# The setup of a two-branch attention kernel: a word fill of ones, the order of the sync queue's first transfers, and one signal per buffer

### Which function is being tuned?

```python
xn = _layernorm(x)
x  = x + attn(xn) + ffn(xn)

# branch one: 16 heads of width 8, causal
scores = einsum('bhqd,bhkd->bhqk', q, k) / 8 ** 0.5 ; softmax ; @ v ; @ Wm + bm

# branch two: 16 heads of width 64, 32 of them rotary, keys and values from a latent of 16
q = concat([q_nope, rope(q_rope)]) ; k = concat([kv, rope(k_rope)])
att = where(tril, q @ k / 8, -inf) ; softmax ; @ v ; @ Wo
# then a mixture of 8 experts, two of them taken for each row, and a shared one
```

### Which lines change?

The ones are written as 4-byte words that hold two of them each, so a fill has half as many elements. The fills of buffer 0 stay at the head of VectorE's stream, and those of buffer 1 move behind `prep_kk(0)`. On the sync queue `stack_b(0)` moves ahead of the mask's rows; the rows of buffer 0 follow it, then the two reads of batch 0, and then the rows of buffer 1. The rows of each buffer get a semaphore of their own (d_ms), and `max_two` waits for that of its buffer.

```diff
+TWO_ONES = struct.unpack("f", struct.pack("I", 0x3F803F80))[0]
...
+        d_ms = [sem(f"d_ms{i}") for i in range(2)]
...
-                w.wait_ge(d_mk, 96)
+                w.wait_ge(d_ms[s], 32)
...
-                for i in range(2):
-                    for r in (32, 96):
-                        e.memset(ksA[i][r:r + 32], 1.0).then_inc(s_k1, 1)
+                setup_ones(0)
+
+            def setup_ones(i):
+                for r in (32, 96):
+                    e.memset(ksA[i][r:r + 32].bitcast(F32), TWO_ONES).then_inc(s_k1, 1)
...
             prep_kk(0)
+            setup_ones(1)
...
+            def mask_rows(s):
+                w.wait_ge(s_mk, 1)
+                e.dma_start(qsB[s][48:64].bitcast(F32), bc(same[0:16].bitcast(F32), H)).then_inc(d_ms[s], 16)
+                e.dma_start(qsB[s][114:128].bitcast(F32), bc(same[18:32].bitcast(F32), H)).then_inc(d_ms[s], 16)
...
             stack_a(0)
-            w.wait_ge(s_mk, 1)
-            for s in range(2):
-                e.dma_start(qsB[s][48:64].bitcast(F32), bc(same[0:16].bitcast(F32), H)).then_inc(d_mk, 16)
-                e.dma_start(qsB[s][114:128].bitcast(F32), bc(same[18:32].bitcast(F32), H)).then_inc(d_mk, 16)
-            stacks_b(0)
+            stack_b(0)
+            mask_rows(0)
+            read_b(0, 0)
+            read_b(0, 1)
+            mask_rows(1)
             w.wait_ge(s_ksi, 1)
```

More of the change, by code:

```diff
@@ L1 @@
 from contextlib import ExitStack
+import struct
 import numpy as np
```

### What does the profiler show before the change?

One profiled execution on the slowest core, in us unless ns is written; L12 is line 12 of the kernel. 1 busy time (PEld: TensorE's weight loads), 2 busy tenths in 40 slices (PEclk: granted clock), 3 DMA queues, 4 the chain that ended last, 5 costly groups with the idle time before them and its releaser, 6 DMA issues.

```text
span 1447.2 us, 40077 instructions
## 1 busy us (share of the span) xinstructions
PE 1332.3 (92%) x16484; PEld 939.5 (65%) x16484; DVE 1137.8 (79%) x2298; ACT 850.8 (59%) x1329; POOL 709.6 (49%) x800
## 2 busy tenths in 40 slices
PE   3588899999999999999999999999989999999986
PEld 2455566676776667676666767667666766666654
DVE  6765697888978788897879798897969888787623
ACT  1035566666665667666666666666656665666562
POOL 4343446545545555554454654545555454555112
PEclk9568999999999999999999999999999999999998
DMA  5745444355545434454554434544533554454100
GB/s 143 148 112 120 112 114 112 79 124 124 125 113 129 116 99 101 112 131 106 124 123 118 118 76 124 127 116 111 135 99 77 123 127 112 114 130 111 23 2 15
DMA packets 139993, 156.43 MB, mean 108 GB/s; under 512 B 32896, under 2 KB 126756, under 8 KB 133668
## 3 DMA queue, kind: packets, MB, share of 16 engines
q1 hardware_dynamic: 139812, 153.87, 45.4%
HBM read 83.10 MB, written 67.11 MB: 104 GB/s over the span
## 4 chain that ended last, share of the span: by engine, by line
PE 61%; DVE 26%; issue 8%; ACT 2%; DMA 1%; SPq 1%; POOL 0%; DVEq 0%; POOLq 0%
PE ps L222 21%; PE psm L222 15%; PE pse L222 11%; DVE R L763 10%; PE psv L222 8%; PE ps L349 2%; DVE rt L834 2%; DVE tc_ L727 1%; PE ps L415 1%; DVE ts_ L728 1%; DVE ts_ L729 1%; DVE xs L703 1%; DVE th L886 1%; DVE pB L718 1%; DVE vA L736 1%
## 5 line engine op out<-in xcount | busy, mean ns | idle before, releaser
L763 DVE TRANSPOSE_TENSOR_REDUCE R<-psm 128x32 f32<-128x1024 f32 x384 | 478.4, 1246 | 200.0 <-PE psm L222 198.0
L1137 ACT ACTIVATE PT<-pse 128x1024 f32<-128x1024 f32 x384 | 393.6, 1025 | 326.3 <-PE pse L222 326.2
L222 PE MATMUL pse<-qsB,ks 128*128 128x512 f32 (+1 forms) x768 | 217.6, 419 | 2.0 <-ACT pse L1141 1.3
L1289 POOL TENSOR_TENSOR sm<-sm,half 128x2 f32<-128x2 f32 x32 | 23.0, 718 | 351.5 <-DVE sm L678 351.5
L222 PE MATMUL psm<-qsB,ksm 128*128 128x256 f32 (+1 forms) x640 | 142.5, 338 | 46.8 <-DVE R L763 32.9
L222 PEld LDWEIGHTS psm<-qsB,ksm 128*128 128x128 f32 x640 | 96.3, 196 | 78.3 <-DVE R L763 56.3
L1141 ACT ACTIVATE pse<-maskb 128x512 f32<-128x512 bf16 x256 | 143.4, 592 | 4.1
L222 PEld LDWEIGHTS pse<-qsB,ks 128*128 128x128 f32 (+1 forms) x768 | 104.8, 195 | 33.1 <-ACT pse L1141 14.2
L1151 ACT ACTIVATE OT<-psv 128x512 f32<-128x512 f32 x128 | 76.1, 595 | 78.7 <-PE psv L222 78.7
L1325 POOL TENSOR_TENSOR tc_<-tc_,ts_ 128x512 f32<-128x512 f32 x64 | 81.9, 1280 | 68.3 <-DVE ts_ L729 68.3
L222 PE MATMUL psv<-PT,vA 128*9 128x128 f32 x3072 | 101.4, 279 | 12.4 <-issue 10.6
(11 more groups left out here) (196 smaller groups left out, 2803.9 us busy)
## 6 DMA issues: line engine op xcount, KB each, us to landing
scrB<-pB SPq DMA_DIRECT2D x64, 768.0 KB, 5.6
qsB<-scrB SPq DMA_DIRECT2D x128, 384.0 KB
scrA<-pA SPq DMA_DIRECT2D x128, 96.0 KB, 2.3
qsA<-scrA SPq DMA_DIRECT2D x128, 64.0 KB
ksA<-scrA SPq DMA_DIRECT2D x128, 64.0 KB
xs<-in_x SPq DMA_DIRECT2D x16, 256.0 KB, 2.8
qsA<-scrA SPq DMA_DIRECT2D x128, 32.0 KB
ksA<-scrA SPq DMA_DIRECT2D x128, 32.0 KB
```

The source lines that it names most:

```text
L222: return e.matmul(o, l, r, start=start, stop=stop, skip_group_check=True)
L763: e.tensor_reduce(red, MX[:].rearrange("p i (c q) -> p (i c) q", q=32), AX.X, ALU.max, apply_transpose=True).then_inc(s_mr, 1)
L1137: e.activation(PT[g % 4], EX[:], ACT.Exp, scale=(8.0 ** -0.5, 0.125)[br]).then_inc(s_pt, 1)
L1289: e.tensor_tensor(sm[:, 1, c], sm[:, 0, c], half[:, 0:2], ALU.pow).then_inc(s_pw1, 1)
```

### What were the times without the change?

| | |
|---|---|
| time of the runs | 1451.46 us median, 3 runs (1438.32 to 1458.58) |
| the profiled execution | 1449.03 us, of which the span from first to last instruction is 1447.2 us |
| mean granted TensorE clock in it | 0.948 |
| busy shares of the span | PE 92%, DVE 79%, ACT 59%, POOL 49% |

### What was predicted before the run?

The loop was taken as bound by TensorE, the gain lying in the setup: 10.4 us at max_two(0, 0), so 1449.03 - 10.4 = 1438.6 us, or 1441.1 by the median. Forecast 1440, range 1428 to 1452.

### Faster or slower?

The edit saved 0.81% of the run time.

The changed kernel takes 1436.55 us (median of 20 runs, 1425.05 to 1452.41); the one before, with 20 runs beside them, 1446.16 us: 9.6 us less by the medians. The ratio is 0.9919, with a 95% interval of 0.9892 to 0.9947, which is 11.7 us, between 7.7 and 15.6. The gain is under the 2% that counts as a change here, and its interval lies clear of no change. The profiled execution has a span of 1434.6 us, 12.6 under that of before.

A forecast was written before the change was run, and what follows sets the result against it.

The forecast's parts named there:

- The fills: Head of VectorE: a fill of 1024 elements takes 0.91 us, so statistics start at 4.20, 6.2 us earlier.
- The gap that was kept at 0.48 us: Head of VectorE: the issue time before each fill was taken to stay at 0.48 us.
- The end taken for the two moved fills beside GpSimd, 0: Behind prep_kk(0): the two moved fills slow GpSimd's pB by 0 us; the other bound was 1.8.
- The order: Sync queue: scrB at 29.7, then buffer 0's rows, then the reads; buffer 1's rows behind cost the reads nothing.
- the sum: Bytes before branch two: scrB to 35.4, rows to 39.1, reads to 48.8, plus 2.2: max_two(0, 0) at 51.0, gaining 10.4.
- The first rival: Sync queue: buffer 1's rows mix with the reads, 3.75 us come back, gain 6.6; time 1445, chance 0.17.
- What is late next: stack_a(1) behind buffer 1's rows: scrA lands at 57.2 against 62.32, its reads at 66; cost 0.
- the cover of 6.6 us: Start of batch 1: max_one(1, 0) wants stack_a(1)'s reads at 72.7, they land at 66, 6.6 us to spare.
- The reorder brings nothing: Sync queue: rows of buffer 1 mix with the reads, leaving a gain of 6.6 us; 1445, chance 0.17.
- More than that: Setup: mask's bytes beside scrB's, reads 3.75 us earlier; or shorter TensorE idle time, faster clock; 1434, chance 0.15.
- Lost before the body: Turn c = 0: stack_a(1) lands over 6.6 us later than worked out, so TensorE waits for scrA; 1448, chance 0.09.
- Slower by stalls: Body: two more TensorE stalls of 7.8 us each, 15.6, outweigh the 10.4 gained; 1455, chance 0.09.

The follow-up runs named there:

- e7: Changed kernel with the mask's rows of buffer 0 ahead of scrB's write: max_two(0, 0) at 50.11 us; timed in a repeat, 1430.64 us, 0.9898 of before.
- g1: Changed kernel with the mask's rows of buffer 1 moved behind stack_a(1): 0.9933 of before.
- g2: Changed kernel with buffer 0's mask rows ahead of scrB's write and buffer 1's behind stack_a(1): 0.9921 of before.
- e2: Changed kernel with the four old 2-byte fills at the head of VectorE, so the new queue order and signals alone: 0.9990 of before.
- e1: Kernel before with the fills alone changed (4-byte words, buffer 1's behind prep_kk(0)), old queue order and signal: 0.9912 of before.
- f1: The changed kernel, unaltered, timed and profiled again on another chip: 1439.84 us, 0.9958 of before.
- e4: Changed kernel, but max_two waits for the mask's rows of both buffers: not timed, max_two(0, 0) at 54.71 us.

### Why was the prediction right?

**The fills** were right in kind, and the size was off by 0.4 us to the good. The price of 0.91 us, worked out from two other sizes, is what was measured (0.912). The gap that was kept at 0.48 us shrank to 0.27. The end taken for the two moved fills beside GpSimd, 0, held as far as it was tried: `pB`'s last part takes 2.34 us as before, though a fill runs beside its first 0.45 us.

GpSimd in the changed kernel, which answers to the earlier trace rows:

```profile
26.64 2.34 POOL L1337 TENSOR_TENSOR pB<-tc_,pB 128x1024 fp32r<-128x1024 f32 x1 [1.17 <-ACT pB L1134]
```

**The order** came out by the sum, but the sum did not say which part of the change earned it. It counted bytes: both writes, one buffer's rows, the reads, 51.0. Its working began with the write that no longer stands behind the mask, and put weight on that. The runs show that this is worth nothing (e7), since rows 0 lie ahead of the reads either way, and that the gain is buffer 1's rows. The first rival had this price: with those rows back in the way, 3.75 us of the gain are lost, and what is left (6.6) is little more than the fills.

**51.0 against 50.92 is partly luck.** `pB` was complete 0.68 us earlier than forecast, so the same working gives 50.3. The 0.6 to 1.1 us between that and the two profiles are about what g1 and g2 take off by moving the last rows away: the order of issue is kept to within about 1 us, not strictly. The Trainium skill (DMA: Bandwidth & Descriptors, section "Queues, rings and completion order") leaves room for it: descriptors are consumed in ring order on each engine, but a later one may finish its write before an earlier one. Whether that is the mechanism, no run here tells. Besides, terms of the sum were off against each other. The reads were given 9.7 us from 39.1 on and 2.2 us from the last byte to the start. By their packets they run from 37.67 to 49.73, 12.1 us, and the start follows 1.2 us later. In the kernel before, the last packet of the reads ended at 60.66, 0.75 us ahead of the start, and not at 59.20 as the prediction took it.

**What is late next** was right in kind: `scrA` landed at 54.95, 2.3 us before its forecast, and the cover of 6.6 us held. 0.7 us of the 2.3 come from `pB`, and 1.5 from the 2.2 us that the sum gave to the landing: the last packet of the write ended at 54.24, 0.7 us ahead of it.

**The rivals.** "The reorder brings nothing" falls by e2 and by the idle time. "More than that" was so in its second part alone: the distance from `max_two(0, 0)` to batch 1 is 21.10 us instead of 21.66, because TensorE's clock rose early in it: 0.58 on the mean from 50 to 56 us and 0.99 from 56 to 62, where the kernel before had 0.50 from 60.5 to 66.5 and 0.78 from 66.5 to 72.5. The second unit's low products take 0.50 us for two (at 55.25 above), where the first unit's took 0.79. In e7 it is 20.53. The shorter idle time, which the rival gave as the reason, does not decide it: e1 has 21.08 after 6.99 us of idle time, and g2 21.67 after 3.16. Its first part did not come: `scrB`'s bytes went ahead of the mask's, not beside them. (The prediction has DMA engines busy 0.98 of the time for both kinds of bytes; in its rows the write has 0.82.) "Lost before the body" did not occur. "Slower by stalls" is about the body, and the body decides what a single run shows, as the last section has it; over 20 runs it left 9.6 to 11.7 us where the setup has 11.05, and in the second series, f1, only 6.1.

### What carries over to other kernels?

Rank a queue's transfers by who waits for them first. What counts is which bytes stand ahead of the reads that are waited for, not which transfer is issued early; a shared count over buffers undoes such an order, as e4 shows. Look at the first instructions of the engine that everything hangs on: a fill costs by its elements, and one that is needed later belongs into that engine's next idle stretch. And where runs spread over 20 us, a gain of 4 is read from the place of an instruction in the profile, taken twice, not from the time.

### What did the runs show that was not expected?

**The body varies in one of each two turns.** Two profiles of the same changed program differ by 5.8 us in span (1434.6 and 1428.8). The stalls that the prediction knew, without a releaser, do not account for that. The waits of TensorE from 72 us on (engine, line, what was waited for: us in total, times, longest) are, in the first,

```profile
PE psm L226 <- DVE R L767: 26.6, 35, 2.1
PE psv L226 <- issue: 11.8, 8, 2.6
PE pse L226 <- issue: 2.1, 2, 1.7
PE psm L226 <- issue: 1.1, 1, 1.1
```

and in the second

```profile
PE psm L226 <- DVE R L767: 33.0, 39, 2.1
PE psv L226 <- issue: 6.0, 5, 2.0
PE pse L226 <- issue: 0.3, 1, 0.3
```

The second has 8.7 us less without a releaser, but 6.4 us more behind VectorE's reduction. Over the whole span TensorE is idle 102.3 and 101.0 us, and busy 1332.3 and 1327.8: most of the 5.8 us is the same work done more slowly (mean granted clock 0.950 and 0.953).

The last part of `pB` marks the turns on GpSimd. From 268 us on, one kind of turn takes 40.2 us in both profiles. The other kind takes 41.2 to 45.7 us, and its thirteen turns add up to 562.6 us in the first and 557.8 in the second, 4.8 of the 5.8 us. Three of them, the first two from the first profile and the last from the second (columns as in rows 1):

```profile
350.75:393.50 42.75, 40.21 (x515) 29.23 (x510) 36.34 (x75) 27.15 (x42) 20.41 (x24) 0.96 0.50 112
601.40:647.06 45.66, 42.05 (x515) 30.32 (x511) 36.40 (x75) 27.14 (x42) 20.38 (x24) 0.93 0.46 105
350.27:391.49 41.22, 40.31 (x527) 29.47 (x521) 36.30 (x75) 27.07 (x42) 20.41 (x24) 0.97 0.50 116
```

The first and the last differ by a wait for the reduction; nothing in either stands still without a releaser:

```profile
357.42 0.76 PE L226 MATMUL psm<-qsB,ksm 128*128 128x256 f32 x4 [2.11 <-DVE R L767]
356.92 0.75 PE L226 MATMUL psm<-qsB,ksm 128*128 128x256 f32 x4 [0.47 <-DVE R L767]
```

The one of 45.66 us has that wait of 2.1 us too, 1.3 us without a releaser, and a lower granted clock, 0.93, with which TensorE is busy 42.05 us instead of 40.3. Whether these three make up the whole spread of 20 us, two profiles cannot tell. What starts them was not tried.

**An issue that blocks.** In the changed kernel the first pair of reads took 4.20 us to issue, where 0.85 was usual, with two writes and a buffer's rows queued ahead. In e7 it is `scrB`'s writes, behind the rows, that take 3.64. That the queue was full is a guess; what sets the length of an issue was not tried. It did no harm here: the DMA engines were busy 0.96 of the time from 34.15 to 38.35 us.

**The mask's copies are slow.** 133 GB/s, with the DMA engines busy 0.98 of the time, where the same engines move `scrB` at 325. They go from 30 partitions of the on-chip memory to 30 others; what limits them was not tried.
